# Pacing the weight loads by TensorE's use of the chunks instead of by the number of loads under way

**Profiler page.** How to read it: one execution, slowest core, us unless ns; L and a number is a source line. 1 busy time by engine, 2 the same in 40 slices (tenths; PEclk the granted TensorE clock), 3 DMA queues, 4 the chain that set the end, 5 groups by cost and what they waited for, 6 DMA issues and landing times.

```text
span 127.3 us, 4495 instructions
## 1 busy us (share of the span) xinstructions
PE 119.7 (94%) x2025; PEld 110.2 (87%) x2025; DVE 71.6 (56%) x146; ACT 47.1 (37%) x90; POOL 24.6 (19%) x55
## 2 busy tenths in 40 slices
PE   3999999999997999979999999999999999999990
PEld 3977999999997998968899999988798888788970
DVE  2678999803200303524923019789837799967741
ACT  4176800000000003400890639389942598007110
POOL 5028799800580000000072000000000000000000
PEclk9999999999999999999999999999999999999998
DMA  4999999999999999999779996899990000000004
GB/s 128 382 406 417 410 422 394 407 415 390 430 407 422 409 430 409 425 409 379 296 224 404 389 402 270 306 407 420 420 394 21 0 0 0 5 0 0 0 5 124
DMA packets 5853, 36.83 MB, mean 289 GB/s; under 512 B 1181, under 2 KB 1278, under 8 KB 1482
## 3 DMA queue, kind: packets, MB, share of 16 engines
q1 hardware_dynamic: 5138, 36.38, 71.1%
q10 hardware_dynamic: 696, 0.17, 0.7%
HBM read 36.15 MB, written 0.39 MB: 287 GB/s over the span
## 4 chain that ended last, share of the span: by engine, by line
PE 88%; DVE 4%; DMA 3%; issue 2%; ACT 1%; DVEq 0%
PE ps L684 85%; DMA xa<-x 3%; DVE stats L488 2%; PE ps L834 1%; DVE u L654 1%; PE ps L865 1%; DVE mv L492 1%; DVE xa L678 0%; PE ps L818 0%; DVE u L520 0%; DVE a_s L658 0%; DVE a_s L519 0%; ACT set_a_hi L359 0%; ACT w96t L426 0%; DVE rstd L496 0%
## 5 line engine op out<-in xcount | busy, mean ns | idle before, releaser
L684 PE MATMUL ps<-h_t,raw 128*64 128x96 f32 x768 | 33.0, 247 | 1.0 <-issue 1.0
L684 PEld LDWEIGHTS ps<-h_t,raw 128*64 128x64 f32 x768 | 32.0, 137 | 2.0 <-issue 1.8
L464 DVE TENSOR_TENSOR w_lo<-raw,w_hi 128x2048 fp32r<-128x2048 f32 (+1 forms) x11 | 22.4, 2090 | 0.0
L684 PE MATMUL ps<-k_t,raw 128*64 128x96 f32 x512 | 22.3, 247 | 0.0
L684 PEld LDWEIGHTS ps<-k_t,raw 128*64 128x64 f32 x512 | 21.6, 137 | 0.4 <-issue 0.2
L352 ACT ACTIVATE w_hi<-raw 128x2048 fp32r<-128x2048 f32 x10 | 18.7, 1907 | 6.5 <-DMA raw<-weights 6.5
L390 ACT ACTIVATE dsq<-deg 96x2 f32<-96x2 f32 x1 | 0.2, 204 | 34.2 <-DVE deg L580 34.2
L684 PE MATMUL ps<-q_t,raw 128*64 128x96 f32 x256 | 11.1, 247 | 0.7 <-issue 0.7
L684 PEld LDWEIGHTS ps<-q_t,raw 128*64 128x64 f32 x256 | 10.8, 137 | 0.9 <-issue 0.8
L684 PE MATMUL ps<-ident 128*128 128x128 f32 x38 | 7.1, 359 | 2.1 <-POOL digit L270 2.1
L400 ACT ACTIVATE arena<-arena,nmx 96x96 f32<-96x96 f32 x16 | 5.7, 361 | 8.5 <-DVE nmx L604 8.5
(11 more groups left out here) (148 smaller groups left out, 159.1 us busy)
## 6 DMA issues: line engine op xcount, KB each, us to landing
raw<-weights SPq DMA_DIRECT2D x34, 1024.0 KB, 7.4
xa<-x SPq DMA_DIRECT2D x1, 384.0 KB, 3.5
out<-xa SPq DMA_DIRECT2D x1, 288.0 KB, 2.6
out<-xa ACTq DMA_DIRECT2D x1, 96.0 KB, 2.1
xa<-bias_rows SPq DMA_DIRECT2D x2, 16.0 KB
bt<-bias_t ACTq DMA_DIRECT2D x1, 24.0 KB, 12.2
ecol_i<-edge_cols ACTq DMA_DIRECT2D x1, 18.0 KB, 3.5
arena<-edge_rows ACTq DMA_DIRECT2D x1, 12.0 KB
```

The source lines that it names most:

```text
L464: dve.tensor_tensor(w_lo[:, i % SPLIT_RING, s], raw[:, raw_slot(c), s], w_hi[:, i % SPLIT_RING, s].bitcast(f32), ALU.subtract)\
L684: return pe.matmul(o, l, r, start=start, stop=stop, skip_group_check=shared)
```

**Starting point.**

- median of 3 runs: 130.05 us (129.67 to 130.31)
- the profiled execution's own time: 129.09 us
- its span in the trace: 127.3 us
- mean granted TensorE clock: 0.996
- TensorE busy: 119.7 us, 94% of the span
- VectorE, ScalarE, GpSimd busy: 71.6, 47.1, 24.6 us
- HBM read over the span: 36.15 MB
- a 1 MB chunk from its issue to landing, shortest, median, longest: 5.0, 7.4, 10.1 us
- SyncE's queue idle until a chunk landed: 36.4 us in 18 waits where chunks were counted, 9.0 us in 3 more
- SyncE's queue idle until TensorE was done: 22.2 us in 11 waits

**Reference program.**

```python
def layer0(h):                        # attention
    q, k, v = h @ wq.T + bq, h @ wk.T + bk, h @ wv.T + bv
    q2, k2, v2 = heads(q @ wiq.T + biq), heads(k @ wik.T + bik), heads(v @ wiv.T + biv)
    attn = softmax(q2 @ k2.T / 8 + mask)
    return (attn @ v2) @ wo.T + bo
def layer1(h): return h @ W_sparse.T + bias              # row, col = edges
def layer2(h): return A2 @ (h @ W.T + b)                 # A2: normalised adjacency
def layer3(h): return A3 @ (relu(A3 @ (h @ W1) + b1) @ W2) + b2
for layer in (layer0, layer1, layer2, layer3):
    x = x + layer(relu(layernorm(x)))
```

**Modification.** A chunk up to number 11 is now issued when the chunk four before it has been used; chunks 12 to 19 when the chunk five before it has been used; from chunk 20 on when the one six before has left its place, as before. The wait for the landing of the chunk three before stays for chunk 3 alone, which has no other wait. The ring, the order and the sizes of the loads stay.

```diff
@@ -51,6 +51,11 @@
 RAW_RING = 6
 SPLIT_RING = 5
 IN_FLIGHT = 3
+
+
+def ahead_of(n):
+
+    return 4 if n < 12 else 5 if n < 20 else RAW_RING
 
 
 WARM_UP = 10
@@ -237,13 +242,14 @@
         def _(sp_):
             sp_.dma_start(xa[0:N, :], x).then_inc(ev("x_in"), 16)
             for n, c in enumerate(LOADS):
-                if n >= RAW_RING:
-                    old = LOADS[n - RAW_RING]
+                ahead = ahead_of(n)
+                if n >= ahead:
+                    old = LOADS[n - ahead]
                     if old in WHOLE:
                         sp_.wait_ge(whole_used, WHOLE.index(old) + 1)
                     else:
                         sp_.wait_ge(lo_done, TPC * (split_index(old) + 1))
-                if IN_FLIGHT <= n < len(WHOLE):
+                elif n >= IN_FLIGHT:
                     wait_raw(sp_, LOADS[n - IN_FLIGHT])
                 sp_.dma_start(raw[:, raw_slot(c), :], weights[stored(c)]).then_inc(raw_in[raw_slot(c)], 16)
                 if c == ("iq", 1):
```

**After the run.** Slower: a run takes 1.1% more time than it did.

The changed kernel took 130.44 us (median of 14 executions, 129.19 to 132.93), the kernel before 129.68 us (median of 14 executions, 128.30 to 130.62). The ratio is 1.0108, with a 95% interval of 1.0077 to 1.014: slower by about 1.1%. So the loss is small, between 0.4 and 1.1%.

What follows compares the result with a forecast made beforehand. TensorE was taken as the bound from 8.5 to about 81 us, with DMA engines full. Nothing gets longer and issue waits shrink 0.2 to 0.3 us: 130.05 - 0.25 = 129.8 us, range 128.6 to 131.0.

Steps and rivals of the forecast that it cites:

- TensorE is the bound and does not wait for weights: From 8.5 to about 81 us TensorE is busy; 1.7 us idle is put down to issue, none to weights.
- The strongest way to the slower side: Early chunks land nearer 10.1 us than 6, TensorE stands 0.3 to 0.5 us at some; about 131.5 us; slower 0.21.
- a chunk paced four ahead would land in about 6 us: Chunks issued four ahead are needed after 7.7 us and take about 6 us, with 1.7 us to spare.
- hardly more than two would be under way: Paced by TensorE's use, hardly more than two chunks of weights are under way, in place of three.
- the gain at the waits called "issue": Waits of 0.70 and 0.81 us on the chain, if instructions come late behind full DMA engines, shorten by 0.2 to 0.3 us.
- the engines expected to stay over nine tenths full: The DMA engines stay over nine tenths full under the change, so only 0.2 to 0.3 us gain is counted on.
- the loads of the split stage come when they did: From chunk 20 the old ring wait holds, so the split stage's loads come as before; nothing on the chain gets longer.

Runs made afterwards that it cites:

- moving the blocks: Eight warm-up records out, 32 fillers in, blocks 24 records earlier: changed kernel 129.79 us (ratio 1.0157 to before), kernel before 131.42 us, too scattered for a ratio.

**Why the prediction was wrong.**

The kernel was forecast to gain 0.25 us, to 129.8 us; it became slower, by 1.1% in one measurement (130.44 us against 129.68, ratio 1.0108, interval 1.0077 to 1.014) and by 0.4% in a second (1.0036, 0.9995 to 1.0077). That 130.44 us lies within the stated range of 128.6 to 131.0 bears nothing out: the time moved the other way than the sum, and by another path than the one that the prediction had named for a loss.

**The main cause.** TensorE's own instructions come in blocks of 16 KB (256 instructions) over the same DMA engines as the weights, and in the profiles of the changed kernel they come later. A request is reckoned from TensorE's entry into the block ahead. In the kernel before, the packets of the five blocks asked for between 32 and 59 us started 3.34 us after the request at the mean; in the changed kernel 3.72 us, and 3.92 in a second profile. (Over all nine blocks from 10 us on it is 3.13, 3.29 and 3.49 us.) From about 2.7 to 3.0 us on TensorE is held up, because the tightest blocks last it 5.28 us and the next one can be used 2.2 to 2.6 us after its packet starts. In the profiled pair that is one new wait of 0.79 us at 44.5 us, where before the packet had started 2.9 us ahead of the block's first use. It stretched the 128 records around it by 1.02 us (43.30 to 49.75 us, against 43.38 to 48.81), which is the difference of the spans, 1.0 us; the rest, +0.2 us before chunk 0, -0.3 us at 39 us and +0.15 us after 50 us, nearly cancel. In the second profile of the changed kernel the wait at the same block is 1.07 us. That the load on the DMA engines makes these waits is shown: with half the weight bytes loaded they are all gone, and the old and the changed rule take 126.23 and 126.45 us, a ratio of 1.002. Why the packets start later under the changed rule is not shown: the loads under way in that stretch, from 32 to 59 us, were 2.8 at the mean against 2.9 before.

**Step by step.**

- That TensorE is the bound and does not wait for weights was right. In the changed kernel every chunk landed at least 1.3 us before its first matmul. The strongest way to the slower side had been that the early chunks land so late that TensorE stands at chunks 4 to 11; in the profiled executions none did.
- That a chunk paced four ahead would land in about 6 us was right for chunks 4 to 11: 6.0 to 6.9 us. That hardly more than two would be under way held only there: 2.3 at the mean from 12 to 31 us, against 3.0 before. From 32 to 59 us it was 2.8 against 2.9: the steps from four to five and from five to six ahead each put one chunk more on the queue. Chunks 12, 13, 14, 20, 21 and 22 found three others under way when they were issued, where the old rule, up to chunk 23, never let there be more than two others, and took 7.8 to 9.7 us. The sum had looked at the constant depth and not at the steps.
- The step that failed outright is the gain at the waits called "issue". They had been read rightly, as instructions that come late behind a full set of DMA engines, and then given 0.2 to 0.3 us of gain, with the engines expected to stay over nine tenths full. The sum had no term for the other sign, instructions that come later still. The pacing left no air where the waits are: the busy share of the DMA engines is 0.99 and 0.95 in the windows from 40 to 60 us (1.01 and 1.00 before), they move 382 and 360 GB/s in place of 417 and 408, and from 60 to 70 us they are 0.97 busy in place of 0.81. The waits put down to issue went from 1.7 us in three to 2.2 us in four.
- That these waits can shrink when fewer loads are under way was right, only the change did not do it. With four ahead up to chunk 23 the time from the first matmul of chunk 0 to that of chunk 22 fell from 67.1 to 65.4 us, and with two under way in place of three to 65.8 us; both had 2.0 loads under way from 32 to 59 us.
- That the loads of the split stage come when they did was wrong: chunk 24 landed at 73.9 us in place of 71.2, and chunk 33 at 100.3 in place of 97.1. In the changed kernel this cost nothing; TensorE's work from 85 us on has the same waits as before. But there is little room. With four ahead up to chunk 23 chunk 25, the second of the weights that are split first, landed 3.6 us later than before, TensorE stood for 2.7 us at 81 us and then ran at a granted clock of 0.51 up to 90 us, and the kernel took 132.58 us against 129.40 (ratio 1.0205).

How far the depth of the weights' queue decides is not settled. The Trainium skill, "DMA: Bandwidth & Descriptors", Queues, rings and completion order, has each DMA engine switch in turn between the queues that have work, a packet at a time; by that alone it would be the same for an instruction block whether two or three chunks are queued. The runs neither bear that reading out nor replace it. With two under way, issued at landings, the packets started 2.03 us after the request at the mean, and with three 3.34 us, at engines that were 0.93 to 1.02 and 1.00 to 1.02 busy from 30 to 60 us. But four ahead of TensorE's use also had 2.0 loads under way, and there they started after 3.10 us; and where the changed kernel had 2.3 under way in place of 3.0, its four packets between 10 and 31 us started after 2.74 us at the mean (2.95 in its second profile) against 2.87.

**What stays open.** Which part of the change costs more. Chunks up to 11 paced by TensorE's use and the old rule behind them measured 1.0111 (1.0023 to 1.02), the other way round 1.0038 (0.9984 to 1.0092), by the plain medians 1.003 and 0.997, and yet the one profiled execution of the first was quicker through this stretch than the kernel before (65.8 us against 67.1). Single executions of one kernel differ by 2 us and more, so a profile shows the kind of wait and not its mean. Why the blocks come later under the changed rule is open too. Both the depth of the queue and the moment of a block's request within a chunk are left as reasons; the second was tried by moving the blocks, but the edit also delayed the first chunk by 0.9 to 1.2 us, and nothing follows from it.

**What to carry to other kernels.**

Where TensorE runs thousands of short matmuls without a loop, and the DMA engines are full, its instruction blocks compete with the weights: look for waits put down to issue at a constant distance in instructions, and compare the time that a block of instructions lasts with the time that the next one takes to come. Pacing the loads can help only where the number of chunks under way really falls: count it over the stretch in question, for a rule that widens in steps brings it back at each step (here 2.3 up to 31 us, 2.8 from 32 us on). What is saved by holding loads back has to be checked at the stage behind: here 3.6 us of lateness of one chunk cost TensorE 2.7 us of standing and 3.0 us at a low clock, where the late blocks had cost 2.7 us in all by the half loads (64.4 us against 67.1).

**What the runs showed of the hardware.**

- An instruction block of 16 KB, 256 instructions of TensorE, could be used 2.2 to 2.6 us after its packet started, where TensorE waited for it, and most packets took about 1 us. In the profiled executions, at the five blocks from 32 to 59 us, its packet started 2.2 and 2.6 us after TensorE had entered the block ahead with half loads, 3.0 to 3.9 us with full loads, and 2.0 us with full loads that are issued at landings with two under way.
- Full DMA engines can move less while they look as busy: 417 GB/s at a share of 1.01 before, 382 GB/s at 0.99 in the changed kernel, in the same window.
- After 2.69 us in which TensorE stood, at 81 us with four chunks ahead, the granted clock was 0.51 from 84 to 90 us, the 1.2 GHz level. The work from the first matmul after that wait to the second group of o's matmuls took 7.14 us (83.62 to 90.76); in the changed kernel, at 1.00 throughout, the same work took 4.15 us (82.91 to 87.06). So the wait cost its own 2.7 us and 3.0 us more.
